# Second attention of a fused layer: values and ones as the stationary operand on column groups, four heads at a time

## The diff under test

The weights of a head, transposed as before, are now the moving operand; the stationary operand is the 128x32 values of the head, and, in a second pass, 128x32 ones, so that the sums come out repeated over 32 partitions. Four heads go to the four column groups of the array and to the four partition quarters of one bank. The result is already the transposed form that the output projection wants: VectorE inverts 128x256 sums and multiplies, once for four heads, inside the heads' loop for the first three groups. There are six buffers for transposed weights in place of two. The chunks of the output projection are issued as their group becomes ready.

```diff
-            def values2(h):
-                pe.wait_ge(pT_copied, h + 1)
...
-                mm(values_bank(h, 0), pT[:, h % 2, 0:P], v2[:, 0, h, :], start=True, stop=True)
-                mm(values_bank(h, 1), pT[:, h % 2, P:2 * P], v2[:, 0, h, :], start=True, stop=False)
-                mm(values_bank(h, 1), pT[:, h % 2, 2 * P:3 * P], v2[:, 1, h, :], start=False, stop=True).then_inc(o2_mm, 1)
+            def values2(g):
+                pe.wait_ge(pT_copied, HEADS * (g + 1))
+                wait(pe, o2_done, g - 1)
+                if g == 0:
+                    pe.wait_ge(v_copied, TT)
+                for o in (0, T):
+                    for kt in range(TT):
+                        for j in range(HEADS):
+                            h = HEADS * g + j
+                            of = const[:, C_ONES:C_ONES + V2] if o else v2[:, kt, h, :]
+                            keys_of = pT[h % TURNED_BUFS][:, TT * P * kt:TT * P * kt + T - P * kt]
+                            last = mm(psO[g % 2][V2 * j:V2 * j + V2, o + P * kt:o + T], of, keys_of,
+                                      start=kt == 0, stop=kt == TT - 1, skip_group_check=True)
+                last.then_inc(o2_mm, 1)
...
-            def attended_turned(st):
-            def attended_turned_last():
...
-            for h in range(NH2 + 5):
+            for h in range(NH2 + 3):
...
-                if 0 <= h - 4 < NH2:
-                    values2(h - 4)
-                if h - 4 == NH2 - 2:
-                    attended_turned(0)
-            attended_turned(1)
...
+                if h % HEADS == HEADS - 1 and h > HEADS:
+                    values2(h // HEADS - 1)
...
+                if h >= NH2 and h - NH2 < DC - 2:
+                    pe.wait_ge(o2_done, h - NH2 + 1)
+                    out2(0, 0, range(h - NH2, h - NH2 + 1))
+            pe.wait_ge(s2_max, NH2)
+            for i in range(2):
+                out2(1, i, range(1))
+            values2(DC - 1)
+            pe.wait_ge(o2_done, DC - 1)
+            out2(0, 0, range(DC - 2, DC - 1))
+            for i in range(2):
+                out2(1, i, range(1, 2))
+            pe.wait_ge(o2_done, DC)
             out2(0, 0, range(DC - 1, DC)).then_inc(x2_mm, 1)
             for i in range(2):
-                out2(1, i, range(DC)).then_inc(x2_mm, 1)
+                out2(1, i, range(2, DC)).then_inc(x2_mm, 1)
```

On VectorE, inside its loop over the heads (the two reciprocals and two multiplies of each of the two sets of heads behind the loop are gone):

```diff
+            def attended(g):
+                bank = psO[g % 2]
+                dve.wait_ge(o2_mm, g + 1)
+                wait(dve, o2_done, g)
+                nc.vector.reciprocal(inverse_sums, bank[:, T:2 * T]).then_inc(sums_inverted, 1)
+                dve.wait_ge(sums_inverted, g + 1)
+                nc.vector.tensor_tensor(xnT[:, g, :], bank[:, 0:T], inverse_sums, ALU.mult).then_inc(o2_done, 1)
             for h in range(NH2 + 1):
...
+                if h >= 2 * HEADS and h % HEADS == 0:
+                    attended(h // HEADS - 2)
+            attended(DC - 1)
```

More of the change, by code:

```diff
@@ L37 @@
 V2 = 32
-VC = V2 + 1
-EARLY_HEADS = 12
+HEADS = P // V2
 E = 32
@@ L53 @@
 TRIOS = (NG + 2) // 3
-QK_BUFS, SM_BUFS, LAT_BUFS = 4, 5, 4
+QK_BUFS, SM_BUFS, LAT_BUFS, TURNED_BUFS = 4, 5, 4, 6
 OUT_STEPS = H - LAT_BUFS
@@ L264, in layer @@
         rope_b = arena[:, high_at + 4096:high_at + 4096 + 2 * T].rearrange("p (b n) -> p b n", b=2)
[L265 to L268, removed]
+        pT = [arena[:, o:o + 3 * P] for o in (w_at, w_at + 3 * P, wa_at, wa_at + 3 * P, wa_at + 6 * P, wa_at + 9 * P)]
+        v2 = arena[:, w_at + 768:w_at + 768 + TT * D].rearrange("p (s h v) -> p s h v", s=TT, h=NH2)
+        negm2 = arena[:, w_at + 1792:w_at + 1824].rearrange("p (h s) -> p h s", h=NH2)
+        inverse_sums = xn[:, 0, 0:T]
         ends_at = BLOCK * (W_EXP + W_GU)
@@ L326, in layer @@
         maxima_behind = [psO[1], psA[0]]
[L329 to L333, removed]
+        x2_banks = [[(psE[0], slice(0, D))], [(psE[1], HALVES[0]), (psF[0], HALVES[1])]]
         def turned_bank(h):
@@ L367, in layer @@
             sem(n) for n in ("qa_mm", "qa_copied", "kpe_mm", "kpe_done", "kpe_spread", "qk_copied", "v_mm", "v_copied"))
-        nope_mm, q2_turned, kpe_turned, v_ones = sem("nope_mm"), sem("q2_turned"), sem("kpe_turned"), sem("v_ones")
+        nope_mm, q2_turned, kpe_turned, sums_inverted = sem("nope_mm"), sem("q2_turned"), sem("kpe_turned"), sem("sums_inverted")
         q2_mm, q2_done, s2_mm, s2_max, s2_exp, pT_mm, pT_copied, o2_mm, o2_done, back_mm, back_copied, x2_mm = (
@@ L735, in weights_back @@
                 act.wait_ge(pT_mm, h + 1)
-                wait(act, o2_mm, h - 1)
-                nc.scalar.copy(pT[:, h % 2, :], turned_bank(h)).then_inc(pT_copied, 1)
+                if h >= TURNED_BUFS:
+                    act.wait_ge(o2_mm, (h - TURNED_BUFS) // HEADS + 1)
+                nc.scalar.copy(pT[h % TURNED_BUFS], turned_bank(h)).then_inc(pT_copied, 1)
             def values_copied(st):
                 act.wait_ge(v_mm, st + 1)
-                nc.scalar.copy(v2[:, st, :, 0:V2], psO[st][:, :].rearrange("p (h v) -> p h v", h=NH2)).then_inc(v_copied, 1)
+                nc.scalar.copy(v2[:, st, :, :], psO[st][:, :].rearrange("p (h v) -> p h v", h=NH2)).then_inc(v_copied, 1)
             for i in range(NH2 + 3):
@@ L753, in _ @@
                     exps(i - 1)
[L754 to L758, removed]
             root(3, 0)
@@ L800, in _ @@
                     shared_silu(3)
-                    act.wait_ge(back_mm, TT + 2)
+                    act.wait_ge(back_mm, 1)
                     nc.scalar.copy(owT.rearrange("p g t -> p (g t)"), psS[0][:, 0:TRIOS * T]).then_inc(back_copied, 1)
@@ L968, in _ @@
             after_tiles(2, o1_mm, OUT_STEPS + 1, [[(bank, slice(0, D))] for bank in psO])
-            nc.vector.memset(v2[:, :, :, V2:VC], 1.0).then_inc(v_ones, 1)
             dve.wait_ge(colsum_mm, 1)
@@ L1470, in transposes2 @@
                 last.then_inc(pT_mm, 1)
-            def values2(h):
-                pe.wait_ge(pT_copied, h + 1)
-                if h == 0:
+            def values2(g):
+                pe.wait_ge(pT_copied, HEADS * (g + 1))
+                wait(pe, o2_done, g - 1)
+                if g == 0:
                     pe.wait_ge(v_copied, TT)
-                    pe.wait_ge(v_ones, 1)
-                elif h == EARLY_HEADS:
-                    pe.wait_ge(q2_turned, 2 * NH2)
-                mm(values_bank(h, 0), pT[:, h % 2, 0:P], v2[:, 0, h, :], start=True, stop=True)
-                mm(values_bank(h, 1), pT[:, h % 2, P:2 * P], v2[:, 0, h, :], start=True, stop=False)
-                mm(values_bank(h, 1), pT[:, h % 2, 2 * P:3 * P], v2[:, 1, h, :], start=False, stop=True).then_inc(o2_mm, 1)
-            def attended_turned(st):
[L1485 to L1488, removed]
-            def attended_turned_last():
[L1492 to L1495, removed]
+                for o in (0, T):
[7 more added lines that the diff above has]
+                last.then_inc(o2_mm, 1)
             def out2(st, i, chunks):
@@ L1513, in _ @@
                     transposes2(h - 3)
-                if 0 <= h - 4 < NH2:
-                    values2(h - 4)
-                if h - 4 == NH2 - 2:
-                    attended_turned(0)
-            attended_turned(1)
[L1519 to L1524, removed]
+                if h % HEADS == HEADS - 1 and h > HEADS:
+                    values2(h // HEADS - 1)
+                if h == NH2:
+                    pe.wait_ge(ld_wo2, 16)
+                    pe.wait_ge(q2_turned, 2 * NH2)
+                if h >= NH2 and h - NH2 < DC - 2:
[10 more added lines that the diff above has]
+            pe.wait_ge(o2_done, DC)
             out2(0, 0, range(DC - 1, DC)).then_inc(x2_mm, 1)
             for i in range(2):
-                out2(1, i, range(DC)).then_inc(x2_mm, 1)
+                out2(1, i, range(2, DC)).then_inc(x2_mm, 1)
             for st in range(TT):
@@ L1623, in hidden_back @@
                 if g == 2:
-                    pe.wait_ge(back_copied, TT + 2)
+                    pe.wait_ge(back_copied, 1)
                 for c in range(FC):
```

## The computation

```python
qf = concatenate([q_nope, rope(q_pe)], -1)          # 96 columns
kf = concatenate([k_nope, rope(k_pe)], -1)
scores = einsum("bnhd,bmhd->bhnm", qf, kf) / sqrt(96)
probs = softmax(where(tril, scores, finfo.min), -1)
out = einsum("bhnm,bmhd->bnhd", probs, vf)[..., :32].reshape(b, n, 16 * 32)
x = x + out @ Wo
```

## Where the time went without the edit

| | |
|---|---|
| median of 3 runs (lowest, highest) | 612.09 us (609.75, 612.18) |
| the profiled execution: its time, its span | 608.62 us, 606.6 us |
| TensorE busy, whole span | 578.5 us, 95% |
| VectorE / ScalarE / GpSimd busy, whole span | 329.2 / 365.5 / 266.4 us |
| from 470 to 495 us (25 us of the heads' loop), PE / DVE / ACT / POOL busy | 25.0 / 16.36 / 19.93 / 7.84 us |
| granted TensorE clock in that stretch | 1.00 |
| a turning multiply, 128x256 or 64x256 out of PSUM, DVE | 416 to 426 ns |
| masking and maximum of one head, DVE | 292 + 420 ns, with 83 ns for each read of the accumulator |
| one head on ACT: two exponentials, two copies | 402 + 493, 478 + 575 ns |
| last stretch: DMA of the last down weights in the chain | 581.45 us to 600.74 us |

### One profiled run, no edit

The page is one execution under the profiler, slowest core; times in us unless marked ns, Lnnn a source line. Parts: engine busy times, 40 slices in busy tenths (PEclk is TensorE's granted clock), DMA queues, the critical chain, the costliest instruction groups (busy, mean ns, idle before and its releaser), DMA issues.

```text
span 606.6 us, 15578 instructions
## 1 busy us (share of the span) xinstructions
PE 578.5 (95%) x5995; PEld 433.0 (71%) x6056; DVE 329.2 (54%) x628; ACT 365.5 (60%) x495; POOL 266.4 (44%) x217
## 2 busy tenths in 40 slices
PE   7999979999999999999999999999998999999976
PEld 5977657777777777777777778886557987465443
DVE  5888658666656666667666763662144665301001
ACT  3542667878788787887788788991126775111001
POOL 0350456777787688687787767110002221000000
PEclk8999999999999999999999999999999999999999
DMA  8953592313213113113114115006997025699995
GB/s 331 418 231 79 138 371 62 73 43 72 46 43 69 43 43 69 43 43 70 43 43 93 40 26 113 4 3 242 418 374 300 1 97 218 215 421 418 416 417 228
DMA packets 29754, 97.31 MB, mean 160 GB/s; under 512 B 4752, under 2 KB 9616, under 8 KB 24976
## 3 DMA queue, kind: packets, MB, share of 16 engines
q1 hardware_dynamic: 29712, 96.71, 46.5%
HBM read 77.29 MB, written 0.52 MB: 128 GB/s over the span
## 4 chain that ended last, share of the span: by engine, by line
PE 80%; ACT 7%; issue 4%; DMA 4%; DVE 3%; SPq 1%; POOL 1%; ACTq 0%; DVEq 0%
PE psS L1277 12%; PE psO L1293 8%; PE psO L1306 8%; PE psO L1390 4%; PE psO L1296 4%; PE psO L1295 4%; ACT arena L675 4%; PE psM L1244 4%; PE psS L1613 4%; DMA arena<-w_ends 3%; PE psO L1216 3%; PE psS L1194 3%; PE psO L1186 2%; PE psM L1643 2%; PE psO L1217 2%
## 5 line engine op out<-in xcount | busy, mean ns | idle before, releaser
L557 POOL TENSOR_TENSOR arena<-arena 128x1024 bf16<-128x1024 f32 x112 | 212.0, 1893 | 73.5 <-ACT arena L675 68.7
L675 ACT ACTIVATE arena<-psS 128x1024 f32<-128x1024 f32 x129 | 130.6, 1014 | 59.9 <-PE psS L1277 59.8
L665 ACT COPY psS<-arena 128x1024 f32<-128x1024 f32 x126 | 128.8, 1022 | 3.1
L1293 PE MATMUL psO<-arena 128*128 128x257 bf16 x512 | 123.1, 275 | 0.2 <-DVE arena L905 0.2
L888 DVE TENSOR_REDUCE arena<-psM 128x1 f32<-128x512 f32 x170 | 111.4, 684 | 20.0 <-PE psM L1244 20.0
L1296 PE MATMUL psO<-arena 128*128 128x128 bf16 x512 | 113.5, 222 | 0.0
L1295 PE MATMUL psO<-arena 128*128 128x129 bf16 x512 | 112.1, 219 | 0.0
L1277 PE MATMUL psS<-arena 64*128 64x256 bf16 x1536 | 95.2, 269 | 0.0
L879 DVE TENSOR_TENSOR arena<-psO,arena 128x512 bf16<-128x512 f32 x64 | 44.1, 690 | 75.3 <-ACT arena L655 75.2
L1277 PEld LDWEIGHTS psS<-arena 64*128 64x128 bf16 x1536 | 74.2, 94 | 14.6 <-ACT psS L665 1.1
L1306 PE MATMUL psO<-arena 128*128 128x129 bf16 x1024 | 79.2, 221 | 0.1
(11 more groups left out here) (223 smaller groups left out, 770.7 us busy)
## 6 DMA issues: line engine op xcount, KB each, us to landing
arena<-w_exp SPq DMA_DIRECT2D x22, 1024.0 KB, 17.7
arena<-arena SPq DMA_DIRECT2D x128, 128.0 KB, 2.4
arena<-w_exp SPq DMA_DIRECT2D x25, 512.0 KB, 15.7
arena<-w_block SPq DMA_DIRECT2D x12, 768.0 KB, 11.0
arena<-w_pair SPq DMA_DIRECT2D x7, 1088.0 KB, 18.4
arena<-w_o SPq DMA_DIRECT2D x1, 4096.0 KB, 19.8
arena<-w_ends SPq DMA_DIRECT2D x2, 1536.0 KB, 18.3
arena<-ctx SPq DMA_DIRECT2D x4, 512.0 KB, 13.3
```

The source lines that it names most:

```text
L557: nc.gpsimd.tensor_tensor(p_lo[:, b, :], p_f[b], p_hi[b], ALU.subtract).then_inc(s_plo[b], 1)
L665: nc.scalar.copy(psS[s % 2][:, :].rearrange("p (i s) -> p i s", i=GROUP), minus_max[:, j, :].unsqueeze(1).to_broadcast([P, GROUP, T])).the ...
L675: nc.scalar.activation(p_f[b][:, part], psS[s % 2][:, part], ACT.Exp).then_inc(s_pf, 1)
L1293: mm(psO[0][:, 0:VW], ph, v, start=g == 0 and i == 0, stop=False, skip_group_check=True)
```

## A guess before measuring

The prediction took TensorE to bound the heads' loop, one head every 2.09 us. Its terms, -0.9 + 1.3 + 1.1 - 0.5 = +1.0 us, gave 613.1 us; it predicted 612.9 us, between 609.0 and 616.0.

## Timing with the edit

Change in run time: +0.74%.

The changed kernel took 613.53 us (median of 12 runs, 612.79 to 620.49), the kernel before 609.87 us (12 runs, 608.10 to 612.18). The ratio is 1.0074, 95% interval 1.0056 to 1.0092: slower by 0.7%. The time lies inside the stated range of 609.0 to 616.0 us. The profiled execution of the changed kernel took 614.89 us, that of before 608.62 us.

A forecast was written before the change was run, and what follows sets the result against it.

The forecast's parts named there:

- a loss of 1.0 us: Whole kernel: -0.9 + 1.3 + 1.1 - 0.5 = +1.0 us, passed on to the end, giving 613.1 us.
- the new products for four heads: Heads' loop, TensorE: a group of four heads on four column groups takes about 1.4 us against 2.36 before.
- a reciprocal of 256 columns: VectorE's inversion of sums: 1.75 us at 6.2 ns a column; with the 0.43 us multiply, 2.2 us per group.
- each of two inversions inside the loop: Between a maximum and the next turning: each stalls TensorE near 2.4 us; those four-head stretches grow about 1.3 and 1.1 us.
- 4.7 us less 2.2: Inside the loop: 4.7 us from a scores product's end to the scores after next, against 2.2 us of TensorE work.
- the four heads ahead of the first inversion: First four-head stretch of the loop, which has no inversion: shrinks by 0.9 us.
- The slack of 0.38 us: Kernel before, heads' loop: scores start 0.38 us after GpSimd finishes its sum, so VectorE and GpSimd have little slack.
- the tail and the router: Behind the last scores: transposes saved, last inversion waited for, first residual about unchanged, layer norm limits; 0.5 us gained at router.
- The strongest way to the other side: Loop stalls absorbed by run-ahead; saved 4 x 1.0 us products and 0.9 us transposes show fully: 607.5 us; faster by over 0.5%: 0.21.

## Afterwards

### Why the prediction was right in range and too small in size

The time lay in the stated range by luck. The forecast added a loss of 1.0 us to 612.1 us, the median of three runs of the kernel before, and twelve runs put that kernel at 609.87 us; the loss was 3.7 us, and the two errors nearly cancel. "Slower by more than 0.5%", which came true, had been given a chance of 0.19.

The main cause of the measured outcome (613.53 us against 609.87, ratio 1.0074) is the inversion of the sums on VectorE inside the heads' loop. Taking the sums from ones as the stationary operand repeats them over 32 partitions and lays them along 256 columns, so that four reciprocals of 256 columns stand where four of 12 or 4 columns stood. One took 1.75 us, and with its multiply it stands in front of the next head's turning; TensorE waited 5.1 us in the loop where it had waited 0.2, and 1.3 us with the two inversions of the loop left out. Without these two, the stretch from scores 7 to 11 fell from 10.99 to 9.40 us, and at full clock the next one from 9.70 to 8.10 us; the kernel took 611.29 us (1.0028 of before, 1.0011 to 1.0045). With all work kept and the same two reciprocals cut into quarters, one per head, it took 610.39 us (1.0017, 1.0002 to 1.0032). So it is the block that costs, not VectorE's total: by these two runs 2.2 to 3.1 us of the 3.7. The Trainium skill, in "TensorEngine Tiling (Array Packing)", section "PSUM Bottleneck", says that tiling makes TensorE faster but not the emptying of PSUM, which may become the limit; the trace agrees in so far as TensorE, with shorter products, now waits behind VectorE's work on PSUM (5.1 us), though it is the place of that work and not its sum that sets the wait.

The second cause is that the saved work of TensorE brought nothing. The products of values had stood in a time in which TensorE would otherwise have waited for the next head's query, and without them it waits.

Point by point:

- That the new products for four heads would take about 1.4 us in place of 2.36: right, 1.44 us. Four column groups overlap here as they did for the experts.
- That a reciprocal of 256 columns would take 1.75 us, from 6.2 ns a column between 1 and 64 columns: right, 1.754 us. The Trainium skill, in "VectorE: DVE Perf Modes", section "First, the fixed hardware budget", calls it an iterative divide with a repeat count of 8. The trace fits that: a multiply takes 0.425 us for the same columns.
- That each of two inversions inside the loop would stall TensorE by near 2.4 us and, less the saved work, lengthen its four heads by 1.3 and 1.1 us: the mechanism was right, the terms were not. (By the prediction's own figures, 4.7 us less 2.2, less 1.0 saved, it is 1.5 us for the first.) The longest wait was 1.9 us, and leaving the inversions out shortened the stretches by 1.6 us each, less than forecast; they grew by 1.77 and, at full clock, by 1.40 us all the same, as the saving was missing in them.
- That the four heads ahead of the first inversion would take 0.9 us less: wrong, and this is the step that failed (the same saving was counted in the other stretches). They took 9.40 us in place of 9.23. I counted TensorE's work and not the latency of a query: from its product through two multiplies on VectorE and the sum on GpSimd to its scores is 1.75 us, and between them TensorE now has scores, transposes and one query, 1.41 us, where 0.59 us of values had stood as well. The slack of 0.38 us that the prediction itself had read in front of the scores is less than those 0.59 us. The saving turned into waits of 0.34 and 0.30 us and into a slower start of the scores behind them. With the two inversions in the loop left out, the three stretches still added up to 26.89 us against 26.75 before, so nothing of the saved work arrived; with no inversion at all the kernel took 610.16 us (1.0004 of before, 0.9990 to 1.0017).
- That the tail and the router would gain 0.5 us: wrong by 0.7. Scores 15 to the first residual grew by 0.45 us (I had assumed about equal), the layer norm behind it shrank by 0.28 us.
- The sum at full clock is 0.17 + 1.77 + 1.40 + 0.45 - 0.28 = +3.5 us, against +1.0 forecast and +3.7 between the medians. The third stretch is taken from the run that filled TensorE's stall with idle products (9.70 us). The profiled execution lost 1.6 us more, behind a stall of 1.9 us, when the granted clock fell to 0.50, which is 1.2 of 2.4 GHz. How often the other executions did so is not shown; the run with the idle products, whose trace has no such fall, took 615.16 us and so was no faster. That 3.5 and 3.7 lie so close says little: for the other runs the same sum, taken from scores 3 to the end of their traces, misses the difference of the medians by up to 2 us.

The strongest way to the other side (a faster kernel, 607.5 us), that the stalls would be absorbed by run-ahead, did not come about. Putting the scores one head further behind the queries, meant to give that run-ahead, made it worse (616.81 us, 1.0126 of before): the waits for GpSimd fell from 5.1 to 1.2 us, but TensorE's next products for four heads then waited 3.2 us for a copy on ScalarE, which stood behind the same inversion by way of the maxima. The same order without the two inversions took 610.51 us (1.0021): heads followed each other in 1.42 us where nothing else held them, but TensorE waited 2.7 us for ScalarE's copies. What the order and the buffers would need so that the saving of about 1 us per four heads arrives is not shown.

### What to carry to other kernels

Before taking work from a busy engine out of a software pipeline, compare what is left between a product and its use with the latency of the path through the other engines: here 0.59 us of work per head had filled a part of a latency of 1.75 us, and taking it out gained nothing. When operands are swapped, look at the shape that the small side results take: sums that were one column per head became 256 columns per group, and a reciprocal is paid by the column (0.16, 0.55 and 1.75 us for 1, 64 and 256). If such a block has to stand in a loop, cut it up: four pieces of 0.55 us, one per head, lengthened each stretch by 0.3 us over the kernel without them, where one block of 1.75 us lengthened it by 1.6 us.

### What the runs showed of the hardware that was not expected

After TensorE had been idle for most of 2 us (busy 0.37 of 2 us), its granted clock was 0.78, 0.50 and 0.87 in the next three stretches of 2 us while it was fully busy again, and the new products of four heads (32 records) took 2.01 us in place of 1.44. After the first inversion in the same execution, a stall of the same length, the clock stayed at 1.00. In the run with the scores one head further behind, a stall of 2.5 us was followed by products of 256 columns at 1.06 us in place of 0.59. In the run without any inversion TensorE waited 1.00 us behind the first residual (busy 0.98 of 2 us), and then the clock stood at 0.91, 0.50 and 0.74 from 510 to 516 us. So the length of one stall did not tell whether the clock would fall.

Ahead of the changed code, profiled executions of nearly the same program differed by up to 3.3 us: the first addition to the residual in front of the second attention began at 448.65 us in the kernel before and at 449.80 in the changed one, and in the six other runs between 448.80 and 451.97 us. The granted clock in the first 50 us was between 0.86 and 1.00, but does not order them: the execution with 1.00 was there 1.1 us later than that of the kernel before, with 0.93. These differences are nearly as large as the whole effect studied here, so the stretches between fixed points say more than one span does.
